# Masking only the local columns on TensorE, the eight newest compressed columns on VectorE, and the three compressed context products in one group

### What is the reference?

```python
q  = rope(rmsnorm(h @ Wq + bq)); lk = rope(rmsnorm(h @ Wlk + blk)); lv = h @ Wlv + blv
cs = where(block_ends <= pos, q @ ck.T * scale, -1e9)     # 128 compressed keys, one for 16 tokens
attn = softmax(concat([cs, sink_s]))                      # with one sink score a head
ctx_c = attn[..., :C] @ cv + attn[..., C:] * sink_v
ls = where((d >= 0) & (d <= 128), q @ lk.T * scale, -1e9) # local window
ctx_l = softmax(ls) @ lv
out = (0.5 * (ctx_c + ctx_l)) @ Wo + bo
```

### What was edited?

The mask tile shrinks to three patterns of 256 local columns (first tile, even, odd), so the identity product writes 256 columns instead of 266 to 386; the score products add to it and write the other columns. VectorE adds a 128x8 mask for the eight newest compressed columns of four heads in PSUM ahead of the maxima, with a semaphore between it and the second maximum. In `context`, the third compressed product moves from behind the eight local products to directly behind the first two, and its wait on `p_low` with it; `ctx_done` now comes from the last local product.

```diff
-        mask = put("mask", [P, NT, LW], BF16)
+        mask = put("mask", [P, 3, 2 * P], BF16)
+        mask_own = put("mask_own", [P, P // R])
...
-                        t.matmul(out, ident_b[:], mask[:, i, 0:n], start=True, stop=False)
-                        product(out, [...], [...], False, True)
+                        t.matmul(psum[:, SC_BANK + h, 0:2 * P], ident_b[:], mask[:, 1 + i % 2 if i else 0, :], start=True, stop=True, skip_group_check=True)
+                        product(out, [...], [...], False, True, True)
...
                     t.matmul(psum[:, V_BANK, :], cv_split[0:n, 1, :], ent[0], start=False, stop=True, skip_group_check=True)
+                    pe.wait_ge(s["p_low"], u + 1)
+                    t.matmul(psum[:, V_BANK, :], cv_split[0:n, 0, :], ent[1], start=False, stop=True, skip_group_check=True)
                     for c in range(2):
                         pe.wait_ge(s["p_ready"], 3 * u + 2 + c)
                         for h in range(HG):
-                            t.matmul(psum[:, V_BANK, h * P:(h + 1) * P], v_ring[:, c, h * HD:(h + 1) * HD], probT[:, c, h, :],
-                                     start=False, stop=True, skip_group_check=True)
-                    pe.wait_ge(s["p_low"], u + 1)
-                    ins = t.matmul(psum[:, V_BANK, :], cv_split[0:n, 0, :], ent[1], start=False, stop=True, skip_group_check=True)
+                            ins = t.matmul(psum[:, V_BANK, h * P:(h + 1) * P], v_ring[:, c, h * HD:(h + 1) * HD], probT[:, c, h, :],
+                                           start=False, stop=True, skip_group_check=True)
                     ins.then_inc(s["ctx_done"], 1)
...
+                    own = sc[:, :, LC + width(u) - P // R:LC + width(u)]
+                    v.tensor_tensor(own, own, bc(mask_own[:], 1, HG), ALU.add).then_inc(s["own_masked"], 1)
                     v.tensor_reduce(mx[:, 0, :], sc[:, :, 0:2 * P], AX, ALU.max)
+                    dve.wait_ge(s["own_masked"], u + 1)
                     v.tensor_reduce(mx[:, 1, :], sc[:, :, LC - 1:LC + width(u)], AX, ALU.max).then_inc(s["max_done"], 1)
```

More of the change, by code:

```diff
@@ L266, in build @@
                  "qk_biased qk_squared ms_ready rstd_ready rstd_kept swap_ready rot_own rot_added rot_ready k_turned q_turned k_high k_ready q_high qk_ready v_out v_placed "
-                 "scored max_done nmax_ready exps_done inv_ready sink_kept prob_ready ent_prob prob_own p_turned p_ready p_low ctx_done ctx_ready ctx_low "
+                 "scored own_masked max_done nmax_ready exps_done inv_ready sink_kept prob_ready ent_prob prob_own p_turned p_ready p_low ctx_done ctx_ready ctx_low "
                  "out_done acc_done sv_in sv_zeroed sv_set sv_used sink_sum")
@@ L338, in _ @@
                 load(mask[:], "mask", s["mask_in"])
+                load(mask_own[:], "mask_own", s["mask_in"])
                 chunk(0)
@@ L396, in _, with product @@
                 last = [None]
[L398 to L402, removed]
+                def product(out, lhs, rhs, start, stop, free=False):
+                    t.matmul(out, lhs[1], rhs[0], start=start, stop=free, skip_group_check=free)
+                    t.matmul(out, lhs[0], rhs[0], start=False, stop=free, skip_group_check=free)
+                    last[0] = t.matmul(out, lhs[0], rhs[1], start=False, stop=stop, skip_group_check=free)
                 def turn_qk(u):
@@ L414, in score @@
                     if u == 0:
-                        pe.wait_ge(s["mask_in"], 16)
+                        pe.wait_ge(s["mask_in"], 32)
                     if heads[0] == 0:
@@ L423, in score @@
                         out = psum[:, SC_BANK + h, 0:n]
-                        t.matmul(out, ident_b[:], mask[:, i, 0:n], start=True, stop=False)
-                        product(out, [qT[:, part, h, :] for part in range(2)], [keys[:, part, h, 0:n] for part in range(2)], False, True)
+                        t.matmul(psum[:, SC_BANK + h, 0:2 * P], ident_b[:], mask[:, 1 + i % 2 if i else 0, :], start=True, stop=True, skip_group_check=True)
+                        product(out, [qT[:, part, h, :] for part in range(2)], [keys[:, part, h, 0:n] for part in range(2)], False, True, True)
                     if heads[-1] == HG - 1:
@@ L808, in maxima @@
                     dve.wait_ge(s["scored"], u + 1)
+                    if u == 0:
+                        dve.wait_ge(s["mask_in"], 32)
                     sc = psum[:, SC_BANK:SC_BANK + HG, :]
+                    own = sc[:, :, LC + width(u) - P // R:LC + width(u)]
+                    v.tensor_tensor(own, own, bc(mask_own[:], 1, HG), ALU.add).then_inc(s["own_masked"], 1)
                     v.tensor_reduce(mx[:, 0, :], sc[:, :, 0:2 * P], AX, ALU.max)
+                    dve.wait_ge(s["own_masked"], u + 1)
                     v.tensor_reduce(mx[:, 1, :], sc[:, :, LC - 1:LC + width(u)], AX, ALU.max).then_inc(s["max_done"], 1)
@@ L1856, in shape_constants @@
     t = np.arange(P)[None, :]
-    mask = np.zeros((P, NT, LW), f)
     cur, prev = np.where(t <= s, 0, MASKED), np.where(s + P - t <= WIN, 0, MASKED)
[L1859 to L1863, removed]
+    mask = np.stack([np.concatenate(m, 1) for m in ((cur, np.full((P, P), MASKED)), (cur, prev), (prev, cur))], 1).astype(f)
+    mask_own = np.where(R * np.arange(P // R)[None, :] + R - 1 <= s, 0, MASKED).astype(f)
     trigT = np.ascontiguousarray(trig[:, 0:NT].transpose(2, 3, 1, 0).reshape(3 * HALF, S).astype(f))
@@ L1872, in shape_constants @@
     return {"ident": np.eye(P, dtype=f), "ident_b": np.eye(P).astype(bf16), "tri": tri, "consts": consts, "pads": pads,
-            "trigT": trigT, "trig_c": trig_c, "bmask": bmask, "mask": mask.astype(bf16)}
+            "trigT": trigT, "trig_c": trig_c, "bmask": bmask, "mask": mask.astype(bf16), "mask_own": mask_own}
 def kernel(**inputs):
```

### What does the profiler show before the change?

How to read it: one execution, slowest core, us unless ns; L and a number is a source line. 1 busy time by engine, 2 the same in 40 slices (tenths; PEclk the granted TensorE clock), 3 DMA queues, 4 the chain that set the end, 5 groups by cost and what they waited for, 6 DMA issues and landing times. The chain is left out here.

```text
span 1297.3 us, 24482 instructions
## 1 busy us (share of the span) xinstructions
PE 1176.2 (91%) x7525; PEld 1023.5 (79%) x7525; DVE 966.3 (74%) x2582; ACT 891.6 (69%) x3218; POOL 513.2 (40%) x416
## 2 busy tenths in 40 slices
PE   5979999999999999999999999988679977899990
PEld 3768888888888888888888888876457866788880
DVE  7568878787878787787878777774985647767673
ACT  3479989889898989989898988883313325444340
POOL 3123334343334343343334333330017744566661
PEclk9879999999999999999999999999799988999995
DMA  8062111111111111111110000002005557576768
GB/s 298 1 190 69 30 36 30 36 31 36 39 30 37 30 36 29 36 31 35 31 55 15 1 2 1 2 1 82 1 9 193 159 193 198 99 116 113 116 106 277
DMA packets 73889, 91.71 MB, mean 71 GB/s; under 512 B 14434, under 2 KB 65731, under 8 KB 73283
## 3 DMA queue, kind: packets, MB, share of 16 engines
q1 hardware_dynamic: 58594, 68.75, 17.4%
q0 software_dynamic: 14448, 19.31, 8.8%
q10 hardware_dynamic: 720, 2.10, 0.4%
HBM read 66.63 MB, written 40.66 MB: 83 GB/s over the span
## 5 line engine op out<-in xcount | busy, mean ns | idle before, releaser
L627 ACT ACTIVATE prob<-psum,nmx,rstd_q 128x256 f32<-128x256 f32 (+16 forms) x512 | 242.6, 521 | 0.0
L1081 POOL TENSOR_TENSOR prob<-prob,inv 128x512 f32<-128x512 f32 x64 | 83.0, 1297 | 300.2 <-DVE inv L820 300.2
L1085 POOL TENSOR_TENSOR rstd<-ms_eps,half_const 128x4 f32<-128x4 f32 x64 | 88.4, 1381 | 190.2 <-DVE ms_eps L786 190.2
L400 PE MATMUL psum<-w_split,h_now 128*128 128x512 f32 x384 | 159.3, 415 | 3.4 <-DVE h_now L875 3.4
L1572 POOL DMA_INDIRECT acc<-y_out,xs_t x79 | 124.2, 1572 | 90.1 <-DVE y_out L1817 86.4
L402 PE MATMUL psum<-w_split,h_now 128*128 128x512 f32 x384 | 153.8, 400 | 0.0
L401 PE MATMUL psum<-w_split,h_now 128*128 128x512 f32 x384 | 153.4, 399 | 0.0
L607 ACT ACTIVATE squares<-qk_tok 128x128 f32<-128x128 f32 x512 | 152.1, 304 | 0.7 <-DVE qk_tok L779 0.4
L455 PEld LDWEIGHTS psum<-probT,v_ring 128*128 128x128 f32 x1024 | 119.2, 192 | 13.0 <-ACT probT L649 13.0
L455 PE MATMUL psum<-probT,v_ring 128*128 128x128 f32 x1024 | 126.9, 277 | 0.0
L627 ACT ACTIVATION_READ_ACCUMULATOR prob<-psum,nmx,rstd_q 128x1 f32 x512 | 122.2, 239 | 0.0
(11 more groups left out here) (300 smaller groups left out, 3613.4 us busy)
## 6 DMA issues: line engine op xcount, KB each, us to landing
xs<-in_pads SPq DMA_DIRECT2D x45, 273.0 KB, 3.4
xs_t<-xs SPq DMA_DIRECT2D x79, 136.5 KB, 2.6
w_stage<-in_w_groups SPq DMA_DIRECT2D x48, 96.0 KB, 1.9
acc<-in_pads SPq DMA_DIRECT2D x2, 2176.0 KB, 14.6
w_ex<-in_w_ex SPq DMA_DIRECT2D x9, 480.0 KB, 9.6
stage<-in_w_ex SPq DMA_DIRECT2D x7, 608.0 KB, 4.7
sh_raw<-in_w_sh SPq DMA_DIRECT2D x1, 2304.0 KB, 8.3
x_acc<-in_x SPq DMA_DIRECT2D x2, 1024.0 KB, 7.1
```

The source lines that it names most:

```text
L400: t.matmul(out, lhs[1], rhs[0], start=start, stop=False)
L627: ins = a.activation(prob[:, h, lo:hi], psum[:, SC_BANK + h, lo:hi], ACT.Exp, bias=nmx[:, c, h:h + 1], scale=rstd_q[:, h:h + 1], accum_out ...
L1081: g.tensor_tensor(prob[:, heads, at], prob[:, heads, at], bc(inv[:, 0, heads], 2, 2 * P), ALU.mult).then_inc(s["prob_ready"], 1)
L1085: g.tensor_tensor(rstd[:, 0, :], ms_eps[:, 0, :], half_const[:, 0:HG], ALU.pow).then_inc(s["rstd_ready"], 1)
```

### What were the times without the change?

| what | before |
|---|---|
| median of 3 runs | 1297.75 us (1293.9 to 1299.47) |
| profiled execution, its own time | 1299.35 us |
| span of its trace | 1297.3 us |
| busy: TensorE, weight loads | 1176.2 us (91%), 1023.5 us (79%) |
| busy: VectorE, ScalarE, GpSimd | 966.3 us (74%), 891.6 us (69%), 513.2 us (40%) |
| 300 to 400 us, in the units: TensorE, VectorE, ScalarE | 100.00, 80.73, 90.55 us, granted clock 1.00 |
| mask product, mean of 256 (L424) | 311 ns; 285 ns with 266 columns, 336 ns with 386 |
| one local context product (L455), its weight load | 277 ns, 192 ns |
| in the unit at 452 us: the scaled maxima `nmx` (L814) | start 457.87, 0.17 us |
| in that unit: ScalarE's first exponential (L627) | start 459.19 us |

### What happened to the run time?

Change in run time: +1.2%.

The change made the kernel slower: a median of 1311.7 us (4 runs, 1310.23 to 1314.98) against 1298.61 us (4 runs), ratio 1.0116 with a 95% interval of 1.0093 to 1.014.

A forecast was written before the change was run, and what follows sets the result against it. The prediction took TensorE to bound the units at 13.06 us; its savings (7.7 and 5, together about 12.5 us) turn into a wait, and a ring of about 13.3 us adds about 12 us: 1309 us, range 1292 to 1320.

The forecast's parts named there:

- The ring: Context evacuation through ScalarE, VectorE's low part, third and local products: about 13.3 us against TensorE's 13.06, 0.25 more per staging unit.
- TensorE's savings as a wait: In the units, TensorE's saving of about 12.5 us (mask 7.7, switches 5) turns into a wait for the low part.
- The strongest way to the other side: Low part arrives in time as ScalarE and VectorE shift forward; TensorE keeps its 12.5 us: 1285 us; chance of faster 0.17.
- VectorE's small mask: On VectorE after the low part: it delays only the scaled maxima `nmx`, which have about 1.1 us to spare.
- The switch of operand types: On TensorE, grouping the three compressed products saves one switch a unit: 64 times 0.08, or 5 us.
- The last 16 units: Units where VectorE has less to do ahead of the low part: nearly no loss from the wait.
- The sum: Over all units: some 0.25 us more in each of 48, about 12 us, nearly nothing in the last 16; 1309 us total.

### Why was the prediction right, and which terms were off?

The main cause of the slowdown is the early wait for the low part of the turned probabilities. The third compressed product needs it, and at its new place it needs it about 1.7 us earlier in the unit. In the kernel before, VectorE's result lay ready 1.57 us before TensorE came to it. After the move TensorE comes to it first, in all 53 units of the stretch that was read: in one wide unit the third product starts 0.05 us after VectorE's result and 0.41 us later than TensorE could have started it. With only this move made in the kernel before, it took 1313.15 us against 1295.75; with only the mask's part of the change it took 1288.34 us.

**The ring: right, in place and size.** The prediction said that end of context, ScalarE's evacuations and exponentials, VectorE's chain to the low part, third and local products, and end of context would close into a ring of about 13.3 us in a wide unit where TensorE's own unit was 13.06. Measured 13.38 us: 5.51 from the evacuation to VectorE's reciprocal, 5.49 from there to the end of the low part, 0.05 until the third product starts, and 2.33 to the next evacuation. Forecast were 5.52, 5.46, 0.03 to 0.22 and 2.2. The last term was 0.13 short, and what the forecast set aside for the start of the waiting product covers it: that product takes 0.34 us to the next start, where one in a row takes 0.24. The forecast worked out the ring in one wide unit and took its 0.25 us for all of the first 48 without a reason; the units away from a group's ends lost 0.23 to 0.32 us. That the ring has no slack was shown by one more operation of VectorE, of 0.60 us, just ahead of the low part: 0.58 us more a unit in the changed kernel, 36 us in all; the same operation in the kernel before cost 9.8 us.

**TensorE's savings as a wait: right.** The prediction said that what TensorE saves would be lost in the wait. With the move alone the units were 13.06 us apart, with the whole change 13.07, so the narrow mask bought nothing there. With the third product at its new place but fed with the high part, so that it waits for nothing, the kernel took 1284.91 us, faster than before. The strongest way to the other side was 1285 us, with the low part in time after all as ScalarE and VectorE shift forward. This run shows that its size was fair. It did not come: VectorE did not shift forward, since its chain hangs on the end of the context.

**VectorE's small mask: right.** The prediction said that it delays only the scaled maxima, which have time to spare. It takes 0.19 us, behind the low part, and the scaled maxima still stood there 1.35 us before the first exponential (471.29 + 0.17 to 472.81). The kernel with it and without the move was 7.4 us faster than before.

**The switch of operand types: too large.** The prediction took 0.08 us a unit, 5 us, from one duration: a compressed product behind plain fp32 ones takes 0.48 us, behind its like 0.40. With the wait out of the way the move gave 1.8 us in all units of the trace. The third product gained 0.08, but the local products behind it went from 1.74 to 1.78 us. The term was not on the path that set the end, so the total did not suffer.

**The last 16 units: too small.** Forecast was nearly no loss, because VectorE stages no weights there and so has less to do ahead of the low part (0.27 us from start to start); ten of them lost 0.13 us each. Without that weight operation VectorE's next one, the first of the rotation, waits for the addition of the bias: from the start of the one to that of the other went 1.40 us with the weight operation between them (450.91 to 452.31) and still 1.26 without it (775.67 to 776.93), so the ring became 0.14 us shorter and not 0.27.

**The sum.** In the traces the units grew by 18.2 us where 12 were forecast. In the units with staging, 0.28 us each instead of 0.25 was nearly right; the rest came from the last 16, from the units at the start of a group (up to 0.69 us) and from about 2 us in the first ones, which with the move alone did not show. By the medians it was 13.1 us, against a forecast of 11; the kernel before came to 1295.75 and 1295.22 us in its larger sets of 18 and 8 runs, and against those the change cost 16 us. In the traces the stretch behind the units differed by up to 10 us. So the total came closer than its terms: that 1309 lies within 3 us of 1311.7 is in part luck.

**GpSimd: a neighbour, not in the prediction.** Moving the low part one operation earlier on VectorE let the wait go in narrow tiles (12.46 us a unit, where the kernel without the wait took 12.44) and brought another in most wide ones, 13.38 us and more, on GpSimd: its power, the one ahead of the scaling of the keys, took 2.45 us in place of 1.38, and that kernel took 1314.19 us. The Trainium skill, on the page "SBUF — State Buffer", section "Who interferes with whom", says that a VectorE instruction with two SBUF inputs contends with a GpSimd one that reads SBUF, and that the later of them blocks. The traces fit this, and do not prove it: the same power took 1.38 us with one order of VectorE's operations and up to 2.53 us with another, and VectorE instructions with two SBUF inputs ran during it in both. Why it took 1.01 us in one unit and 2.45 in another, with the same VectorE operations in the same order, no run here settles.

### What carries over to other kernels?

Grouping like products on the busiest engine saves a few hundredths of a microsecond a group, but it also moves the moment at which each operand must be there. Before such a move, look up when the producer of the moved operand ends, and add up the chain from the consumer's end back to that producer: if chain and consumer together exceed the unit, the move makes a ring that sets the unit, and every saving elsewhere on that engine becomes a wait. A change made of several parts is worth splitting: here the mask alone was worth 7.4 us, and the move alone cost 17.4.

### What did the runs show of the hardware that was not expected?

The same GpSimd power of 128x4 numbers took 1.38 us in nearly every unit of the changed kernel, and between 1.01 and 2.53 us when one operation of VectorE had moved; a figure of 2.45 us went with a hold-up of TensorE of 0.69 us in its unit. And the gain at a change between plain fp32 and fp32r products is not to be read from one duration: the product that no longer follows the other type gained 0.08 us, and the group that now stands behind it lost 0.04.
